# Layer normalisation split between VectorE and ScalarE in four groups, two moved weight-part steps, and idle TensorE products in the last expert stage

## What was changed

`layernorm_phase` works in four groups of four rows; ScalarE normalises rows 0 to 9 (as `x * rstd + shift`, with a new `shift` made on VectorE) and VectorE rows 10 to 15; VectorE also takes two of the eight copies to `XT`, and `prepare_act` stands behind ScalarE's copies. In the sparse parts the bias product moves into the route block; the first four high parts (`early_highs`) move behind the route block's f16 copies, or, for kind "two", to the start of `experts_phase`. On VectorE the second low part of the rows moves behind the copy of the logits. In the last part (kind "one") TensorE runs 48 idle products ahead of the first tile and two ahead of each tile.

```diff
--- before.py
+++ after.py
@@ -24,6 +24,7 @@
 HI, LO = 0, 1
 PARTS = ((LO, HI), (HI, LO), (HI, HI))
 WS = 64.0
+BUSY_START, BUSY_TILE = 48, 2
 BIG = 1e30
 
 
@@ -89,20 +90,20 @@
 
 def layernorm_phase(nc, tag, X, XT, ident, xn=None, fetch=None, prepare=None, prepare_act=None, kept=None):
 
-
-    HB = B // 2
+    ACT_ROWS = 10
     with ExitStack() as st:
         m = Mem(nc, st, tag)
         stats = m.sb("stats", [S, B, 6])
         mean_var = m.sb("mean_var", [S, B, 2]) if kept is None else kept[0]
-        eps = m.sb("eps", [S, 1])
-        warm = m.sb("warm", [S, 1])
+        rstd = m.sb("rstd", [S, B]) if kept is None else kept[1]
+        shift = m.sb("shift", [S, B])
         std = m.sb("std", [S, B])
-        rstd = m.sb("rstd", [S, B]) if kept is None else kept[1]
+        eps, warm = m.sb("eps", [S, 1]), m.sb("warm", [S, 1])
         xn = m.sb("xn", [S, B, D]) if xn is None else xn
         banks = [m.bank(f"b{i}") for i in range(8)]
-        stats_done, mv_done, std_done, rstd_done = (m.sem(n) for n in ("stats", "mv", "std", "rstd"))
-        xn_done, turned, evacuated, eps_done = (m.sem(n) for n in ("xn", "turned", "evac", "eps"))
+        stats_done, mv_done, rstd_done, shift_done = (m.sem(n) for n in ("stats", "mv", "rstd", "shift"))
+        eps_done, std_done = m.sem("eps"), m.sem("std")
+        act_rows, dve_rows, turned, evacuated = (m.sem(n) for n in ("act_rows", "dve_rows", "turned", "evac"))
         with nc.Block() as block:
             if fetch is not None:
                 @block.sync
@@ -114,47 +115,80 @@
                 def _(pool):
                     prepare(pool)
 
+            def evacuate(eng, copy, g, c):
+                eng.wait_ge(turned, g * DC + c + 1)
+                copy(XT[:, c, g * GW:(g + 1) * GW], banks[g * DC + c][:, 0:GW]).then_inc(evacuated, 1)
+
             @block.vector
             def _(dve):
-                def statistics(i):
-                    for b in range(i * HB, (i + 1) * HB):
+                def statistics(g):
+                    for b in range(g * GT, (g + 1) * GT):
                         dve.bn_stats(stats[:, b, :], X[:, b, :]).then_inc(stats_done, 1)
-                    dve.wait_ge(stats_done, (i + 1) * HB)
-                    for b in range(i * HB, (i + 1) * HB):
+
+                def aggregate(g):
+                    dve.wait_ge(stats_done, (g + 1) * GT)
+                    for b in range(g * GT, (g + 1) * GT):
                         dve.bn_aggr(mean_var[:, b, :], stats[:, b, :]).then_inc(mv_done, 1)
 
-                def invert(i):
-                    dve.wait_ge(std_done, i + 1)
-                    dve.reciprocal(rstd[:, i * HB:(i + 1) * HB], std[:, i * HB:(i + 1) * HB]).then_inc(rstd_done, 1)
-
-                def normalise(i):
-                    dve.wait_ge(rstd_done, i + 1)
-                    for b in range(i * HB, (i + 1) * HB):
+                def invert(g):
+                    dve.wait_ge(std_done, g + 1)
+                    dve.reciprocal(rstd[:, g * GT:(g + 1) * GT], std[:, g * GT:(g + 1) * GT]).then_inc(rstd_done, 1)
+
+                def shifts(g):
+                    dve.wait_ge(rstd_done, g + 1)
+                    dve.scalar_tensor_tensor(shift[:, g * GT:(g + 1) * GT], mean_var[:, g * GT:(g + 1) * GT, 0], -1.0,
+                                             rstd[:, g * GT:(g + 1) * GT], ALU.mult, ALU.mult).then_inc(shift_done, 1)
+
+                def normalise(first, last):
+                    dve.wait_ge(rstd_done, first // GT + 1)
+                    for b in range(first, last):
                         dve.tensor_scalar(xn[:, b, :], X[:, b, :], mean_var[:, b, 0:1], rstd[:, b:b + 1],
-                                          ALU.subtract, ALU.mult).then_inc(xn_done, 1)
+                                          ALU.subtract, ALU.mult).then_inc(dve_rows, 1)
 
                 dve.memset(eps[:, :], LN_EPS).then_inc(eps_done, 1)
                 statistics(0)
-                statistics(1)
-                invert(0)
-                normalise(0)
-                invert(1)
-                normalise(1)
+                aggregate(0)
+                for g in range(1, G):
+                    statistics(g)
+                    invert(g - 1)
+                    aggregate(g)
+                    shifts(g - 1)
+                normalise(ACT_ROWS, 3 * GT)
+                invert(G - 1)
+                normalise(3 * GT, B)
+                for g in (2, 3):
+                    evacuate(dve, dve.tensor_copy, g, 1)
+                dve.wait_ge(evacuated, G * DC)
 
             @block.scalar
             def _(act):
+                def normalise(first, last):
+                    act.wait_ge(shift_done, first // GT + 1)
+                    for b in range(first, last):
+                        act.activation(xn[:, b, :], X[:, b, :], ACT.Identity, bias=shift[:, b:b + 1],
+                                       scale=rstd[:, b:b + 1]).then_inc(act_rows, 1)
+
+                def root(g):
+                    act.wait_ge(mv_done, (g + 1) * GT)
+                    act.activation(std[:, g * GT:(g + 1) * GT], mean_var[:, g * GT:(g + 1) * GT, 1], ACT.Sqrt,
+                                   bias=eps[:, 0:1]).then_inc(std_done, 1)
+
                 act.wait_ge(eps_done, 1)
                 act.activation(warm[:, :], eps[:, :], ACT.Sqrt)
-                for i in range(2):
-                    act.wait_ge(mv_done, (i + 1) * HB)
-                    act.activation(std[:, i * HB:(i + 1) * HB], mean_var[:, i * HB:(i + 1) * HB, 1], ACT.Sqrt,
-                                   bias=eps[:, 0:1]).then_inc(std_done, 1)
+                root(0)
+                root(1)
+                normalise(0, GT)
+                root(2)
+                normalise(GT, 2 * GT)
+                root(3)
+                normalise(2 * GT, ACT_ROWS)
+                for g in (0, 1):
+                    for c in range(DC):
+                        evacuate(act, act.copy, g, c)
+                for g in (2, 3):
+                    evacuate(act, act.copy, g, 0)
                 if prepare_act is not None:
                     prepare_act(act)
-                for g in range(G):
-                    for c in range(DC):
-                        act.wait_ge(turned, g * DC + c + 1)
-                        act.copy(XT[:, c, g * GW:(g + 1) * GW], banks[g * DC + c][:, 0:GW]).then_inc(evacuated, 1)
                 act.wait_ge(evacuated, G * DC)
 
             @block.tensor
@@ -162,10 +196,13 @@
                 for g in range(G):
                     for c in range(DC):
                         for t in range(GT):
-                            if c == 0:
-                                pe.wait_ge(xn_done, g * GT + t + 1)
+                            b = g * GT + t
+                            if c == 0 and b < ACT_ROWS:
+                                pe.wait_ge(act_rows, b + 1)
+                            elif c == 0:
+                                pe.wait_ge(dve_rows, b - ACT_ROWS + 1)
                             mm = pe.transpose(banks[g * DC + c][:, t * S:(t + 1) * S],
-                                              xn[:, g * GT + t, c * 128:(c + 1) * 128], ident[0:S, 0:S])
+                                              xn[:, b, c * 128:(c + 1) * 128], ident[0:S, 0:S])
                         mm.then_inc(turned, 1)
 
 
@@ -2079,6 +2116,9 @@
 
         act.wait_ge(self.bias_in, 16)
         act.mul(self.high_rows(), self.bias[:, :], WS).then_inc(self.bias_high, 1)
+
+    def early_highs(self, act):
+
         for n in range(self.EARLY):
             self.make_high(act, n)
 
@@ -2139,7 +2179,7 @@
         w.bias = m.sb("bias", [E, w.F + D])
         w.low_rows = m.sb("low_rows", [E, w.F + D], F16)
         w.kept_rows = m.sb("kept_rows", [E, w.F + D], F16) if w.flat else None
-        layernorm_phase(nc, tag + "n", X, XT, ident, xn=xn, fetch=fetch, prepare_act=w.prepare_act)
+        layernorm_phase(nc, tag + "n", X, XT, ident, xn=xn, fetch=fetch)
         logits_bank, lt_bank = m.bank("logits_ps"), m.bank("lt_ps")
         mid_bank = [m.bank(f"mid{i}") for i in range(4)]
 
@@ -2193,8 +2233,11 @@
 
             @block.scalar
             def _(act):
+                w.prepare_act(act)
                 for g in range(G):
                     act.copy(x2[:, g * GT:(g + 1) * GT, HI, :], xn[:, g * GT:(g + 1) * GT, :]).then_inc(x2_hi, 1)
+                if kind != "two":
+                    w.early_highs(act)
                 if kind == "two":
                     act.wait_ge(weights_in, 16 * n_in)
                     for n in range(G * DC):
@@ -2218,11 +2261,11 @@
 
                 dve.memset(lt_bank[:, :], 0.0).then_inc(lt_zeroed, 1)
                 w.low_bias(dve)
-                for g in (0, 2):
-                    low_parts(dve, g).then_inc(x2_low[0], 1)
+                low_parts(dve, 0).then_inc(x2_low[0], 1)
                 dve.wait_ge(weights_in, 16 * n_in)
                 dve.wait_ge(lt_done, 1)
```

(13 more changed lines are left out.)

## The computation

```python
x = x + _L0_xattn_ref(ctx_1024, _layernorm(x), ctx_1024, ...)   # attention, 16 heads
x = x + _L0_ffn_ref(_layernorm(x), ...)    # 8 experts, top 1, F=1024
x = x + _L1_xattn_ref(_layernorm(x), ...)  # linear attention
x = x + _L1_ffn_ref(_layernorm(x), ...)    # 8 experts, all computed
x = x + _L2_xattn_ref(_layernorm(x), ...)  # attention, heads of 64
x = x + _L2_ffn_ref(_layernorm(x), ...)    # 8 experts, top 2, F=512
x = x + _L3_xattn_ref(_layernorm(x), ...)  # attention, 16 heads
x = x + _L3_ffn_ref(_layernorm(x), ...)    # 8 experts, top 1, F=256

def _layernorm(x, axis=-1, eps=1e-05):
    m = jnp.mean(x, axis=axis, keepdims=True)
    v = jnp.var(x, axis=axis, keepdims=True)
    return (x - m) / jnp.sqrt(v + eps)
```

## The kernel as it stood

| what | value |
| --- | --- |
| three runs, us | 2613.96, 2612.92, 2605.26 (median 2612.92) |
| the profiled execution, us | 2597.31, its span 2595.4 |
| mean granted TensorE clock | 0.917 of full |
| busy | PE 2197.0 us (85%), DVE 1573.8 (61%), ACT 1381.3 (53%), POOL 955.7 (37%) |

### Profiler output for the unedited kernel

The page is one execution under the profiler, slowest core; times in us unless marked ns, Lnnn a source line. Parts: engine busy times, 40 slices in busy tenths (PEclk is TensorE's granted clock), DMA queues, the critical chain, the costliest instruction groups (busy, mean ns, idle before and its releaser), DMA issues. The chain is left out here.

```text
span 2595.4 us, 62474 instructions
## 1 busy us (share of the span) xinstructions
PE 2197.0 (85%) x23896; PEld 1460.3 (56%) x23896; DVE 1573.8 (61%) x3664; ACT 1381.3 (53%) x2919; POOL 955.7 (37%) x1066
## 2 busy tenths in 40 slices
PE   4888499689999999958689999999974993899846
PEld 2556245367777777745546666666652551466524
DVE  3667572476665656636767777777765644555465
ACT  2666463265555555524366666666653652566634
POOL 3543132154454444403423333333313742433135
PEclk7999699899999999968889999999986996899958
DMA  5663271310000000010200000000023224432034
GB/s 118 118 111 78 87 237 35 106 36 14 14 8 14 14 14 2 2 33 1 81 14 15 14 15 9 15 14 9 2 71 95 78 60 113 98 79 68 21 110 127
DMA packets 118580, 139.57 MB, mean 54 GB/s; under 512 B 15072, under 2 KB 107184, under 8 KB 118288
## 3 DMA queue, kind: packets, MB, share of 16 engines
q1 hardware_dynamic: 110900, 115.39, 17.3%
q0 software_dynamic: 7392, 20.19, 2.5%
HBM read 93.25 MB, written 17.47 MB: 43 GB/s over the span
## 5 line engine op out<-in xcount | busy, mean ns | idle before, releaser
L915 DVE TENSOR_REDUCE a_mx<-a_pair 112x2 f32<-112x750 f32 x256 | 237.9, 936 | 196.0 <-PE a_pair L984 196.0
L1223 POOL TENSOR_TENSOR a_kp<-a_kp 125x512 f16<-125x512 f32 x192 | 217.6, 1159 | 259.1 <-ACT a_kp L1314 259.1
L316 POOL TENSOR_SCALAR a_P<-a_P,a_inv 112x375 f32<-112x375 f32 x256 | 148.9, 595 | 378.1 <-DVE a_inv L447 377.0
L853 ACT ACTIVATE a_PT<-a_pair 125x672 f32<-125x672 f32 x256 | 186.3, 731 | 69.9 <-PE a_pair L996 65.2
L354 ACT ACTIVATE a_P<-a_masked,a_least 112x375 f32<-112x375 f32 x256 | 153.4, 600 | 83.5 <-DVE a_least L442 81.6
L1357 DVE SCALAR_TENSOR_TENSOR a_k<-a_p,a_k 128x375 f16<-128x375 f32 x128 | 69.3, 547 | 138.9 <-ACT a_k L1270 138.8
L1314 ACT CAST a_kp<-a_kp 125x512 f16<-125x512 f32 x192 | 110.4, 617 | 76.4 <-DVE a_kp L1376 76.4
L535 PE MATMUL a_p<-a_kc,a_wk 128*128 128x375 f16 x768 | 147.0, 327 | 4.1 <-POOL a_kc L310 4.1
L1456 PE MATMUL a_p<-a_kc,a_wk 128*128 128x375 f16 x768 | 142.2, 327 | 5.4 <-POOL a_kc L1215 5.4
L442 DVE CUSTOM_DVE_ANT_0 a_masked<-a_s,a_mask_add 112x375 f32<-112x375 f32 x256 | 129.9, 545 | 27.1 <-PE a_s L572 26.1
L549 PE MATMUL a_p<-a_wv,a_kc 128*125 128x512 f16 x576 | 141.9, 383 | 5.2 <-DVE a_v L481 3.6
(11 more groups left out here) (420 smaller groups left out, 5271.1 us busy)
## 6 DMA issues: line engine op xcount, KB each, us to landing
a_kc<-in_ctxT SPq DMA_DIRECT2D x64, 375.0 KB, 3.4
a_k<-a_k_parts SPq DMA_DIRECT2D x192, 93.8 KB
w_stage<-in_L_ffn_W SPq DMA_DIRECT2D x32, 512.0 KB, 5.5
w_stage<-in_L_ffn_ew SPq DMA_DIRECT2D x16, 512.0 KB, 5.9
w_stage<-expert_rows SPq DMA_DIRECT2D x16, 448.0 KB, 7.6
a_v_in_sb<-in_ctx SPq DMA_DIRECT2D x16, 375.0 KB
a_q<-a_q_parts SPq DMA_DIRECT2D x48, 112.0 KB, 3.5
w_stage<-in_L_ffn_W SPq DMA_DIRECT2D x16, 256.0 KB, 4.5
```

What stands on the lines that cost most here:

```text
L316: pool.tensor_scalar(P[:, p % 4, r, :], P[:, p % 4, r, :], inv[:, p % 4, r:r + 1], 1.0, ALU.mult, ALU.mult).then_inc(P_done, 1)
L853: act.activation(PT[:, p % 4, :, :], pair_bank[slot["turned", p]][0:KP, :, 0:KT * S], ACT.Exp).then_inc(exp_done, 1)
L915: dve.tensor_reduce(mx[:, b % 2, 2 * pair:2 * pair + 2], pair_bank[slot["score", p]][0:S, :, 0:SK], AX.X, ALU.max).then_inc(max_done, 1)
L1223: pool.tensor_tensor(kp16[:, LO, j, hf, r, :, :].rearrange("p c m -> p (c m)"), kp[:, n % 4, :], kp16[:, HI, j, hf, r, :, :].rearrange("p ...
```

## A guess before measuring

The prediction put each normalisation's length on the whole kernel's path, with VectorE setting it in the last part. Savings of about 17.5 us there plus net about 1 from idle products led to 2595 us, range 2585 to 2606.

## On the chip

Run time stayed within half a per cent, down by 0.43%.

Over 20 runs each, the changed kernel takes 2597.05 us median (2588.68 to 2603.29) and the kernel before 2606.67 us (2601.70 to 2613.96). The ratio is 0.9957, 95% interval 0.9948 to 0.9967: a gain of about 11 us by the ratio, 9.6 us by the medians. The three runs known at the time of the prediction (median 2612.92) lay 6 us above the median of twenty. The profiled execution of the changed kernel took 2593.29 us.

The account below looks back on a forecast made before the run.

Parts of the forecast that it names:

- The forecast level: Whole kernel: predicted 2595 us, range 2585 to 2606; chances 0.83 faster by over 0.3%, 0.13 within 0.3%, 0.04 slower.
- ScalarE takes 0.3 us for a 256-column pass, so it keeps up: Normalisations: 0.3 us per 256-column ScalarE pass, estimated from 448-column copies every 0.49 us; transposes and copies end near 12.1 us.
- a0, r3, a6 and q7 save 1.5 to 2.4 us each: Normalisations of these four parts: ten of sixteen passes leave VectorE and transposes start earlier, saving 1.5 to 2.4 us each.
- q5 about 3.9 and q1 about 2, as the high parts move away: Normalisations of q5 and q1: moving high parts saves about 3.9 and 2 us; q1's moved bias product takes some back.
- a2 keeps 0.5: Normalisation of a2: the weight product now follows the copies, about 2 us for 2048 columns, leaving 0.5 us saved.
- a4 saves 3.5: Normalisation of a4: six passes on VectorE, still held up beside GpSimd's weight work, save 3.5 us.
- The 48 products bring full clock 8 us earlier, worth 3.5; the two a tile cost 2.5, as nothing hides them: Last expert stage: full clock some 8 us earlier gains about 3.5 us; 42 idle products cost 2.5; net about 1.
- The sum: Normalisation savings in a0, r3, a6, q7, q5, q1, a2 and a4 together: about 17.5 us.
- The way to a slower kernel: Blocks after normalisations wait for weights and context, gain vanishes; idle products delay first tile, cost 4 us: 2617 us; slower 0.04.

## Afterwards

### Why the time came out where it did

Parts are named by kind and order: a0, a4 and a6 are attention, a2 linear attention, q1, q5 and q7 the sparse feed-forward parts, r3 the one with all experts. The route block is the block between a sparse part's normalisation and its expert block.

**The main cause.** The kernel is 0.43% faster (2606.67 to 2597.05 us, ratio 0.9957) because seven of its eight normalisations are shorter, and each is a block for whose end all engines wait: by 0.7 to 1.5 us in the four undisturbed ones, by about 3 us in the three where something else stood in the way (GpSimd's weight work in a4, ScalarE's ahead of the copies in q1 and q5). In a2 the weight product behind the copies takes most or all of the gain back. It takes both halves of the change. With the split normalisation alone, the weights' first steps left behind its copies, the kernel gained 0.13% (ratio 0.9987, 0.9975 to 0.9999); with all the rest of the change and the old normalisation, 0.17% (0.9983, 0.9969 to 0.9997). Alone the split shortens the eight lengths by 14.3 us, but the weight work then stands behind the copies and takes 9.7 of that back (18.4, 28.9 and 16.9 us from the copies to the expert block in the three sparse parts, before 14.4, 25.6 and 14.5).

**The forecast level** of 2595 us was 2 us off, but the forecast gain of 17.9 us was not: it was 10 to 11. That the level came near was luck: the three runs it started from lay 6 us above the median of twenty, and this nearly made up for the gain that was too large.

**"ScalarE takes 0.3 us for a 256-column pass, so it keeps up"** is the step that failed. The pass came every 0.49 us (four in 2.06, one in 0.586). The estimate was scaled from 448-column copies by columns alone, and that does not hold: such a copy takes 0.53 us, and the pass over fewer columns, with scale and bias read from SBUF, takes longer. TensorE then waits 0.31 us between rows, its 32 transposes take 7.87 us instead of 6.40, and the normalisation of q7 ends 12.9 us after its start, not 12.1; in the other five that GpSimd or a weight product do not hold up it took 12.5 to 12.9. The Trainium skill, page "ScalarE: Activation LUTs", section "What ACT_TABLE_LOAD costs", has an activation with a bias pointer at about 280 ns plus 0.833 ns a column, 93 ns more for another pointer, and 93 ns overlap back to back. An estimate from these figures is 586 ns for one pass of 256 columns and 493 ns from one to the next; the trace agrees (586 and 491 ns).

**"a0, r3, a6 and q7 save 1.5 to 2.4 us each"**: they saved 0.7, 1.5, 1.5 and 1.3 us, at the lower end or under it, by that same step. When the unchanged kernel was profiled again its lengths were shorter in part, and against them it is 0.7, 1.2, 0.7 and 1.0.

**"q5 about 3.9 and q1 about 2, as the high parts move away"**: the mechanism held. q5's normalisation fell from 16.0 to 12.9 us and q1's from 15.3 to 12.6. The bias product, moved into the route block ahead of the f16 copies, goes with route blocks longer by 0.7, 1.0 and 0.6 us in q1, q5 and q7; the forecast had counted that for q1 alone.

**"a2 keeps 0.5"** is not shown: from the start to the next block's first instruction it took 14.6 us, and before the change 15.2 in one profile and 14.5 in the other. **"a4 saves 3.5"** was nearly right: 23.1 to 20.0 us (22.7 in the second profile before). Its reason held too: GpSimd worked on the weights meanwhile, and VectorE's normalising passes ended within 0.2 us of the ends of GpSimd's three operations (1279.97, 1281.93 and 1286.07 us). The Trainium skill, page "SBUF — State Buffer", section "SBUF: two separate sides", tells of one port pair that these two engines lock against each other for whole instructions. For these passes the trace agrees. A four-column product of two operands was slow there too (2.20 us instead of 0.13), but it ended 1.7 us before the recorded end of the GpSimd operation beside it, so a wait for that end does not explain it; what held it is open.

**"The 48 products bring full clock 8 us earlier, worth 3.5; the two a tile cost 2.5, as nothing hides them"** is about idle TensorE products ahead of the first of the last expert stage's 21 tiles, and ahead of each tile. The clock did come (the granted clock is 1.00 from 2499.7 us, 4.2 us ahead of the first hidden product; before, it came some 9 us behind it), but neither price can be seen. With the 48 alone the ratio to the kernel before was 0.9957, with none 0.9952, with two a tile alone 0.9950, with all 0.9957, each to 0.001 to 0.002. That is 2.5 to 5 us, so prices of the forecast size are not excluded either. The premise failed: a stage busy 29.54 of 30 us was read as TensorE-bound from one profile. When the same kernel was profiled again its 21 tiles took 69.8 us instead of 55.9, with TensorE 6.9 to 8.9 of 10 us busy in the five windows after the clock had come up. Such gaps could hide 42 small products; that they did is not shown.

**The sum**, from the first profiles: 5.0 us in a0, r3, a6 and q7, 3.0 in a4, 0.5 in a2, 2.7 + 3.1 in q1 and q5, less 2.3 in the three route blocks, is about 12 us; with the second profile of the kernel before it is 10.7. Measured were 9.6 to 11, where the forecast had 17.5 for these pieces. One loss is not in it: part a2, from its next block's first instruction to the end, took 612.1 to 612.4 us in the four profiles of the changed kernel and of its three variants with fewer or no idle products, and 610.3 and 610.4 in the two of the kernel before. The change leaves its code there alone, 1.3 to 1.7 us of it came in the last 45 us of the part, and its cause was not found. Other untouched pieces scatter: the first attention part behind its normalisation took between 249.9 and 257.7 us in eight profiles of these kernels.

**The way to a slower kernel**, blocks behind the normalisations waiting for loads and idle products that delay the first tile, did not come: behind the normalisation a4 took 628.4 us (628.6 before) and r3 130.0 (130.0), and the first hidden product of the last expert stage came 34.9 us behind the last copy with the idle products and 34.8 without.

### What to carry to other kernels

When a serial block is shared with another engine, take the price of the other engine's pass from one of the same length and operands, not by scaling columns; then see which engine waits for which row. Shortening one engine's work in a block pays only if nothing else keeps the block open: move the side work out along with it, here ScalarE's weight parts. Profile a kernel twice before calling a stage bound by an engine, or a piece shorter by some tenths of a microsecond: one unusual execution showed a stage of 65 to 72 us as one of 56, and the same kernel's a6 normalisation took 14.5 us in one profile and 13.7 in the other.

### What was not expected of the hardware

In the last expert stage, TensorE's signals, the semaphore updates that tell other engines that a step is done, often came 1 us or more after the start of their matmul, at most 4.9, in seven of eight profiled executions, the second one of the unchanged kernel among them; in the eighth, the first one of that kernel, all came within 0.43 us. Several steps' signals then arrive within 0.2 us, though the matmuls between some of them would need 0.65 us by their spacing (0.11 us for each of six hidden products), so what is late is the telling, or the recorded starts run ahead of the work. The stage's 21 tiles took 55.9 us without it and 65.0 to 72.4 us with it. It came with and without idle products and with either form of the normalisation; what causes it was not found.
